# Dummy products in TensorE's pauses, and twenty small products spread out, in a four-layer graph attention kernel

**Profile.** How to read it: one execution, slowest core, us unless ns; L and a number is a source line. 1 busy time by engine, 2 the same in 40 slices (tenths; PEclk the granted TensorE clock), 3 DMA queues, 4 the chain that set the end, 5 groups by cost and what they waited for, 6 DMA issues and landing times.

```text
span 440.1 us, 7032 instructions; the slowest of 8 cores (435.1 to 440.1 us)
## 1 busy us (share of the span) xinstructions
PE 423.2 (96%) x2684; PEld 274.2 (62%) x2684; DVE 372.2 (85%) x640; ACT 261.5 (59%) x412; POOL 74.3 (17%) x78
## 2 busy tenths in 40 slices
PE   7789989999999999999999999999999899999896
PEld 7679984445545455454554545555545478989796
DVE  4769789899989999686897998878988885989894
ACT  2657158599887886585866868668487022433300
POOL 2066242200000500000000200000600001715350
PEclk9889899999999999999999999999999999999999
DMA  4960002030320221302212033031110200000011
GB/s 135 264 212 3 0 5 95 2 96 3 95 97 1 95 51 47 100 6 90 54 45 96 4 96 96 2 95 45 52 50 4 81 13 1 2 1 1 1 49 48
DMA packets 9265, 24.58 MB, mean 56 GB/s; under 512 B 2320, under 2 KB 3088, under 8 KB 9232
## 3 DMA queue, kind: packets, MB, share of 16 engines
q1 hardware_dynamic: 8800, 24.00, 17.3%
q10 hardware_dynamic: 432, 0.14, 0.2%
HBM read 22.95 MB, written 1.18 MB: 55 GB/s over the span
## 4 chain that ended last, share of the span: by engine, by line
PE 83%; DVE 10%; DMA 2%; issue 2%; ACT 1%; DVEq 0%; SPq 0%; ACTq 0%
PE ps L1353 49%; PE ps L1361 14%; PE ps L1474 7%; DVE tiles L636 4%; PE ps L1458 3%; PE ps L1437 3%; PE ps L1254 2%; DMA tiles<-adj_t_in 1%; PE ps L1286 1%; DVE stats L516 1%; DMA x_all<-x_in 1%; PE ps L1235 1%; DVE x_all L678 1%; DVE work L676 1%; DVE h L542 1%
## 5 line engine op out<-in xcount | busy, mean ns | idle before, releaser
L1353 PE MATMUL ps<-tiles,v 128*128 128x512 f32 x512 | 229.4, 596 | 0.0
L636 DVE SCALAR_TENSOR_TENSOR tiles<-r_row,batch_cols,mask_gt 128x1024 f32<-128x1024 f32 x127 | 159.6, 1285 | 26.0 <-PE ps L1353 26.0
L1353 PEld LDWEIGHTS ps<-tiles,v 128*128 128x128 f32 x512 | 93.8, 190 | 105.3 <-issue 102.9
L1100 ACT ACTIVATE sign<-r_row,batch_cols 128x1024 bf16<-128x1024 f32 x128 | 136.1, 1137 | 30.9 <-PE ps L1458 28.8
L1361 PE MATMUL ps<-v,tiles 128*128 128x129 f32 x768 | 94.8, 283 | 1.9 <-DVE tiles L636 1.8
L1361 PEld LDWEIGHTS ps<-v,tiles 128*128 128x128 f32 x768 | 91.5, 198 | 4.4 <-DVE tiles L636 2.7
L406 POOL TENSOR_TENSOR rstd<-var_eps,minus_half 128x8 f32<-128x8 f32 x8 | 17.5, 2182 | 187.4 <-DVE var_eps L527 187.4
L1474 PEld LDWEIGHTS ps<-w_heads,work_t 128*128 128x128 f32 x256 | 30.8, 192 | 9.5 <-issue 9.5
L1108 ACT ACTIVATE z<-ps 128x1024 f32<-128x1024 f32 x15 | 15.4, 1024 | 35.8 <-issue 24.2
L1088 ACT ACTIVATE v<-h,batch_cols 128x128 f32<-128x128 f32 x120 | 36.5, 390 | 0.0
L636 DVE SCALAR_TENSOR_TENSOR tiles<-r_row,q,mask_gt 128x1024 f32<-128x1024 f32 x28 | 35.8, 1308 | 0.1
(11 more groups left out here) (150 smaller groups left out, 338.7 us busy)
## 6 DMA issues: line engine op xcount, KB each, us to landing
scale_row<-scales_d SPq DMA_DIRECT2D x16, 512.0 KB, 4.0
r_row<-row_exps_d SPq DMA_DIRECT2D x15, 512.0 KB, 4.9
tiles<-adj_t_in SPq DMA_DIRECT2D x8, 512.0 KB, 12.6
scales_d<-scale_t SPq DMA_DIRECT2D x64, 1.0 KB
out<-x_all SPq DMA_DIRECT2D x4, 256.0 KB, 2.2
x_all<-x_in SPq DMA_DIRECT2D x2, 256.0 KB, 3.7
x_all<-x_in SPq DMA_DIRECT2D x1, 512.0 KB, 9.5
off<-w_out_in SPq DMA_DIRECT2D x1, 512.0 KB, 15.7
```

What stands on the lines that cost most here:

```text
L636: nc.vector.scalar_tensor_tensor(tiles[:, k, :], r_row[:, m % ROWS, :], q_j, mask[:, k, :], ALU.max, ALU.mult).then_inc(tile_ready, 1)
L1100: nc.scalar.activation(sign[:, k, :], r_row[:, m % ROWS, :], ACT.Sign, bias=batch_cols[:, b, MINUS_Q, k, hd:hd + 1]).then_inc(sign_ready, 1)
L1353: last = nc.tensor.matmul(acc_t(m, half), v[:, m % 2, k, 0:D], tiles[:, k, half * HALF:(half + 1) * HALF], start=(k == 0), stop=(k == T - 1))
```

**Old kernel.**

- time, median of 3 runs (lowest to highest): 440.97 us (440.89 to 442.96)
- the profiled execution: its time, its span (core 0, the slowest): 441.92 us, 440.1 us
- spans of the 8 cores: 435.1 to 440.1 us
- TensorE busy in the span: 423.2 us (96%)
- VectorE / ScalarE busy: 372.2 us (85%) / 261.5 us (59%)
- chain of waits: TensorE's share: 83%
- granted clock of core 0, 12 to 14, 14 to 16, 16 to 18, 18 to 20 us: 1.00, 0.65, 0.50, 0.99
- the same, 24 to 26, 26 to 28, 28 to 30 us: 0.71, 0.50, 0.93
- the same, 42 to 44, 44 to 46, 46 to 48, 48 to 50, 50 to 52 us: 1.00, 0.83, 0.50, 0.81, 1.00
- idle before `turn(0, 1)`, and before the products after it: 1.07 us, 1.00 us
- adjacency tiles: 8 transfers of 512 KB

**Task.**

```python
def _L0_gnn_ref(h, adj, W, a):
    Wh = jnp.einsum('bnf,fo->bno', h, W)
    a_src, a_dst = (a[:F_out], a[F_out:])
    s_src = jnp.einsum('bnf,f->bn', Wh, a_src)
    s_dst = jnp.einsum('bnf,f->bn', Wh, a_dst)
    e = jax.nn.leaky_relu(s_src[:, :, None] + s_dst[:, None, :], negative_slope=LEAKY_SLOPE)
    masked = jnp.where(adj[None, :, :] > 0, e, NEG_BIG)
    attention = jax.nn.softmax(masked, axis=-1)
    return jnp.einsum('bij,bjf->bif', attention, Wh)
```

**Change tried.** It writes 65 products of `ones` with `ones` (128 x 128, bf16; nobody reads what they make) into the program of the first map, and splits `head_scores`: the vectors of layers 2 and 3 (2 fp32 products of two columns, 4 in the profile) are made before the second map, those of the 8 heads in four pairs (4 in the profile for each pair), before its products 0, 1 and 2 and behind 2.

```diff
-            def head_scores():
+            def layer_scores():
+                pe.wait_ge(w_rest_loaded, 32)
+                pe.wait_ge(empty_ready, 2)
+                for row in range(1, W_HEADS):
+                    nc.tensor.matmul(wa_rest_ps[:, 2 * row - 2:2 * row], w_out[:, row, :], a_cols[:, row, :], start=True, stop=True)
+
+            def head_scores(lo, hi):
                 pe.wait_ge(w_out_loaded, 16)
                 pe.wait_ge(empty_ready, 2)
-                pe.wait_ge(w_rest_loaded, 32)
-                for row in range(1, W_HEADS):
-                    nc.tensor.matmul(wa_rest_ps[:, 2 * row - 2:2 * row], w_out[:, row, :], a_cols[:, row, :], start=True, stop=True)
-                for hd in range(H):
+                for hd in range(lo, hi):
                     last = nc.tensor.matmul(wa_heads_ps[:, 2 * hd:2 * hd + 2], w_out[:, W_HEADS + hd, :],
                                             a_cols[:, W_HEADS + hd, :], start=True, stop=True)
-                last.then_inc(wa_done, 1)
+                if hi == H:
+                    last.then_inc(wa_done, 1)
+
+            def keep_warm(count, dst):
+                for _ in range(count):
+                    nc.tensor.matmul(dst, ones[:], ones[:], start=True, stop=True, skip_group_check=True)
...
             turn(0, 0)
+            keep_warm(5, warm_ps)
             pe.wait_ge(wa_copied, 1)
             values(0)
+            keep_warm(8, warm_ps)
             spread_max(0)
+            keep_warm(24, warm_ps)
             source_row(0)
             mean(0)
+            keep_warm(4, warm_ps)
             for k in range(T - 1):
                 products(0, k)
                 if k == 1:
+                    keep_warm(12, spare_ps)
                     pe.wait_ge(row_ready, 2)
                     turn(0, 1)
+                    keep_warm(12, spare_ps)
...
-            head_scores()
+            layer_scores()
             for k in range(3):
+                head_scores(*((0, 2), (2, 4), (4, 6))[k])
                 products(1, k)
+            head_scores(6, H)
```

**Effect.** The edit hardly moved the run time (-0.49%).

The kernel with the change takes 439.16 us, the median of 9 runs (438.08 to 439.50); the kernel before, run beside it, 441.03 us (9 runs). The ratio estimated from these runs is 0.9951, with a 95% interval of 0.9937 to 0.9964: faster by 0.5%. The medians alone are 1.9 us, or 0.4%, apart. Of all the runs told here, one of the kernel before (491.62 us) and one of an experiment (500.3 us) had the four cores of one die at a granted clock of 0.85 to 0.88, and no number holds them.

The account below looks back on a forecast made before the run. TensorE's fp32 products were taken to bound this part; removing core 0's 3.4 us and core 3's about 1.5 us of low clock gives about 436.7 and 436.8 us, likeliest time 438.1 us, range 436.8 to 440.6.

Parts of the forecast that it names:

- 3.4 of the 5.0 us: Core 0 against core 1, which ended 5.0 us earlier: three stretches at clock 0.50 were taken to cost core 0 3.4 us.
- The price of a stretch: Low-clock stretch on TensorE: 1.7 us at the second turn's 16 products, 1.4 us at the second map's 48.
- The stretch near 15 us: First stretch on core 0, slowing the source row: taken as 0.3 us, since ScalarE and VectorE hide most of it.
- The price of the dummies: At most 78 ns each at full clock: 24 take 1.9 us, 12 take 0.9 us where 1.0 is idle.
- a possible 0.3 us of delay for the first values: The 5 and 8 dummies push the first values by perhaps 0.3 us, where ScalarE waits for a transfer anyway.
- The pause of 2.02 us: TensorE's pause before the source row on core 0, to be filled by 24 dummies taking 1.9 us.
- The sum: Core 0 from 440.1 to about 436.7 us, core 3 from 438.3 to about 436.8; slowest core gains some 3 us.
- the upper part of the range: Top of 436.8 to 440.6 us: a stretch still falls on one core, which sets the time.
- a gain of over 0.5%: Whole kernel faster by over 0.5%: chance 0.60, against 0.34 within 0.5% and 0.06 slower by over 0.5%.
- The way to slower: The clock falls anyway, 24 dummies at half speed outlast the pause by 1.3 us, all later work slips: about 443 us.

**Why the prediction was right in its direction and too large in its gain.**

The main cause of the outcome: stretches of 3.4 us in which TensorE's granted clock is 0.50, the level of 1.2 GHz. On the path they cost their core 1.6 us each. The slowest of the 8 cores had two of them in 23 of 25 runs of the kernel before and has one in all 9 runs of the kernel with the change: its mean span goes from 438.98 to 437.21 us, 1.8 us, and the time by 1.9 us, from 441.03 to 439.16 us (0.5% by the ratio). What shows it: with a further pause of 1.7 us near the end filled by 24 dummies, no core in 6 runs had a stretch, and the time was 437.69 us. Where the clock is up, the two kernels need the same 53.6 to 53.7 us from the first turn to the first head product.

*What the path is, and that the loss is in the clock.* The prediction said that TensorE bounds this part, and put 3.4 of the 5.0 us between core 0 and core 1 on the clock. That was right. Of these 5.0 us, 3.3 are two stretches on the path and about 0.3 the first one, which slowed the source row; 0.6 is a first turn that began later (8.21 against 7.59 us), and 0.8 a transfer of the adjacency matrix that landed late.

*The price of a stretch.* It was read as 1.7 us at the second turn and 1.4 us in the second map. The 1.4 is too small: it held the 48 products against three times the 1.95 us of a group of 16, but groups that follow each other overlap, and the 48 take 5.61 us at full clock and 7.25 with the stretch. Measured by the distance from the first turn to the first head product, it is 1.64 us with the scores spread and the dummies left out, and 1.64 us on the core of the kernel before that had only the one in the second map (55.31 against 53.67 us). The stretch near 15 us was taken as 0.3 us. On core 0, where the late transfer had put the source row into it, about that is left when the rest is taken off. Where it began behind the source row it cost nothing: on two cores with the dummies left out, and on one of the kernel before, where the pause ahead of the second turn shrank from 1.07 to 0.67 us, as the turn waits there for VectorE, and its first head product came as early as elsewhere (53.67 us).

*The price of the dummies.* It was bounded by 78 ns each and a possible 0.3 us of delay for the first values. 24 of them took 1.35 us from the first to what followed, 56 ns each, and the distance from the first turn to the source row is 5.40 us with and without them; the first values weren't delayed. The pause of 2.02 us that 24 dummies were to fit into was that of core 0 with its late transfer. On the seven other cores it was about 1.19 us, and they just fit there too. The Trainium skill, "TensorE: Matmul & The Clock Gate", section "Wait — 56ns, not 53.3ns?", gives 55.6 ns from start to start for back-to-back products of 128 columns at full clock; this trace agrees.

*The step that failed.* The sum took core 0 from 440.1 to 436.7 us and core 3 from 438.3 to 436.8, as if no stretch were left anywhere, and put the likeliest time at 438.1 us; a stretch left on one core was only the upper part of the range. That step failed: the slowest core had exactly one in 9 of 9 runs. The kernel has a place that the sum never looked at, a pause of 1.7 us before the turn of the last map, near 403 us. The change leaves it as it was, and 21 of 72 cores had a stretch. With 8 cores, almost every run has one core that falls there, and that core sets the time. Filling this pause as well left no stretch on any of 48 cores and gave 437.69 us, so the stretch there holds back 1.5 us. It isn't a new fall: filling that pause alone, in the kernel before, took the stretches for each core from 1.22 or more to 0.97 and the time down by 0.16%. One profiled execution of 8 cores had shown none there, and was read as if there could be none.

*Where the sum began.* It began from an unusual execution. The slowest core of the profiled one had three stretches, the late transfer and a span of 440.1 us. In 40 later runs of the kernel before, the slowest core had three in 4, and over the first 25 its mean span is 438.98 us. So the kernel before usually has 1.1 us less to lose than the sum took off, and the gain in time was 1.9 us where 3 were forecast.

*What was luck.* In the profiled execution after the change core 0 and core 3, at 436.3 and 436.2 us, come close to the 436.7 and 436.8 of the sum. Core 0 got there with a late stretch that cost it 1.6 us, because its first turn came 1.0 us earlier than before and its transfer wasn't late; core 3 started 0.4 us earlier. The measured time lies inside the range because the range had room for one stretch left on one core, as a lesser case; it was the rule. The prediction also gave 0.60 to a gain of over 0.5%, and the measured one, 0.49% by the ratio, has an interval that lies on both sides of that line.

*Which part of the change did it.* The prediction added up its parts. They don't add up: the dummies alone took 439.11 us, the spread scores alone 439.38 us, both 439.16 us. Each removed its own stretches (between 12 and 30 us with the dummies, between 40 and 50 us with the spread scores), and either is enough to bring the slowest core from two to one. The second then lowers the number for each core (0.38 with the dummies alone, 0.29 with both) and not that of the slowest, which the late pause holds at one. The 5, 8, 24 and 4 dummies ahead of the first products did nothing that the median shows (439.16 us without them), though without them the slowest core had two stretches in 4 of 9 runs.

*The way to slower.* The prediction saw it in dummies that run at the low clock and outlast the pause. That was seen on none of the eight profiled cores with the change. A small form of it showed when only the 24 dummies at the second turn were kept: on one core a stretch of double length ahead of them had used up the pause, and they came on top, at full clock. Its first head product came 0.9 us late, while a core with the same double stretch and no dummies there lost nothing.

**What to carry to other kernels.**

A program on 8 cores is as slow as its unluckiest core, so count the low-clock stretches of every core in many runs, and find every place where one can begin before pricing the removal of some. Parts of such a change don't add: the time moves when the worst core's number goes down by one, and here the place that nobody had priced was worth 1.5 us, and all the others together 1.9 us. Small bf16 products in a pause that another engine ends cost nothing here as long as they ended before it did, at 56 ns each; on a core whose pause was gone, 24 of them cost 0.9 us.

**What the runs showed of the hardware.**

- The clock fell in two situations: behind pauses of 1 to 2 us between short steps, and with no pause at all, behind 10 fp32 products of two columns each (the profile counts 20) that took 2.2 us. With these in one block it fell there on 14 of 24 profiled cores, 5 of 8 in the kernel before. With the same products parted by groups of wide ones, 1.9 us from one to the next, it fell there on none of the 32 profiled cores of the four kernels that spread them.
- Whether a core falls at a place isn't settled by the program. Cores with the same pauses to 0.01 us (1.07 and 1.00 us at the second turn) fell or didn't, and one kernel had from none to three stretches on a core. The Trainium skill, "TensorE: Matmul & The Clock Gate", section "What's actually happening", describes the gate as watching activity on a clock of its own that the kernel doesn't start, so that the same program meets it at different points from run to run; the spread between the cores agrees. Its section "Why this matters for your kernels" advises against long idle gaps between bursts in mid-kernel. Here keeping to that wasn't enough: the clock fell around pauses of 1.07 and 1.00 us with eight transposes between them, and the fall behind the two-column products had no gap. Whether the transposes count as the wide products do wasn't tried.
- The stretches lasted 3.4 us each, or twice that in the two cases seen, both begun near 15 us and with no dummies ahead of the first products, and their granted clock was 0.50. The Trainium skill, the same page, section "What's actually happening", names two levels, 1.2 and 2.4 GHz; no stretch of the seven profiled executions showed a third.
- Filling a pause of 1.69 us down to 0.27 us was enough to keep the clock up on 48 of 48 cores. How little would do wasn't tried.
